# A second layer norm taken from the first one's statistics, and queries turned inside the cosine rounds

## The edit

`norm_turn` loses gain, shift and the statistics of its own result, and leaves mean, variance and inverse root in tiles of the caller. The second norm's factor is computed once from them: the mean of a normed row is zero and its variance is `var * rstd^2`. The rows of round 0 are multiplied and shifted at the start of the cosine block; those of the next round inside steps 1 to 4 of a round. TensorE turns them at step 5 (`LATE`) through the banks of the values, ScalarE copies them out. The loops over rounds of VectorE and GpSimd are written out.

```diff
-            norm_turn(nc, m, sems, "_query", m.resid, rows, m.xT, leave_moments=True)
-            norm_turn(nc, m, sems, "_qn", rows, rows, qnT, gains[:, 0, :], gains[:, 1, :])
+            stats = [sb2("query_" + n, [P, TILES]) for n in ("mean", "var", "rstd")]
+            again = sb2("query_again", [P, TILES])
+            norm_turn(nc, m, sems, "_query", m.resid, rows, m.xT, kept_stats=stats)
...
                 def queries(n):
+                    pe.wait_ge(s["v_kept"], START + turned_no(n // BATCH, n % BATCH // 2))
...
+                def turn_queries(it):
+                    pe.wait_ge(s["normed"], START + it + 1)
+                    for j in range(TURNS):
+                        number = turned_no(it, j)
+                        if number > 2:
+                            pe.wait_ge(s["v_kept"], START + number - 2)
+                        for ch in range(DC):
+                            for i in range(2):
+                                tr = nc.tensor.transpose(psV[:, (number - 1) % 2, (ch * 2 + i) * P:(ch * 2 + i + 1) * P],
+                                                         rows[:, (2 * j + i) * SEQ_TILES + it, ch * P:(ch + 1) * P], m.ident[:])
+                        tr.then_inc(s["v_made"], 1)
...
                 for n in range(BATCH):
                     keys(n)
+                turn_queries(0)
                 queries(0)
                 queries(1)
                 for it in range(SEQ_TILES):
...
+                    for l in range(BATCH):
+                        n = it * BATCH + l
                         if it < SEQ_TILES - 1:
+                            if l == LATE:
+                                turn_queries(it + 1)
                             keys(n + BATCH)
...
+                def keep_turned(it):
+                    for j in range(TURNS):
+                        number = turned_no(it, j)
+                        act.wait_ge(s["v_made"], START + number)
+                        for i in range(2):
+                            at = (2 * j + i) * SEQ + it * P
+                            op = nc.scalar.copy(qnT[:, :, at:at + P], psV[:, (number - 1) % 2, :].rearrange("p (c i n) -> p c i n", c=DC, i=2)[:, :, i, :])
+                        op.then_inc(s["v_kept"], 1)
...
+                def gain_row(it, l):
+                    i = l * SEQ_TILES + it
+                    nc.vector.scalar_tensor_tensor(rows[:, i, :], rows[:, i, :], again[:, i:i + 1], gains[:, 0, :], ALU.mult, ALU.mult)
+
+                def shift_rows(it):
+                    some = rows[:].rearrange("p (l i) d -> p l i d", i=SEQ_TILES)[:, :, it, :]
+                    v.drain()
+                    nc.vector.tensor_tensor(some, some, gains[:, 1:2, :].to_broadcast((P, BATCH, D)), ALU.add).then_inc(s["normed"], 1)
...
+                for l in range(BATCH):
+                    gain_row(0, l)
+                shift_rows(0)
+                v.wait_ge(s["norm"], START + 16)
+                for it in range(SEQ_TILES):
+                    v.wait_ge(s["kept"], START + BATCH * (it + 1))
+                    for l in range(BATCH):
+                        score(it, l)
+                        if it < SEQ_TILES - 1 and 1 <= l < LATE:
+                            gain_row(it + 1, 2 * l - 2)
+                            gain_row(it + 1, 2 * l - 1)
+                            if l == LATE - 1:
+                                shift_rows(it + 1)
+                        if l >= 3:
+                            moments(nc, m, (l - 3) * SEQ_TILES + it, rows)
+                        if l >= 2:
+                            collect(it, l - 2)
```

More of the change, by code:

```diff
@@ L52 @@
          'active', 'made', 'y_free', 'y_kept', 'back0', 'back1', 'back2', 'back3', 'summed'],
- 'cos': ['v_made', 'v_kept', 'sum_made', 'loaded', 'built', 'made', 'kept', 'scored', 'mixed', 'summed', 'multiplied', 'asked', 'norm'],
+ 'cos': ['v_made', 'v_kept', 'sum_made', 'loaded', 'built', 'made', 'kept', 'scored', 'mixed', 'summed', 'multiplied', 'asked', 'normed', 'shares', 'roots', 'norm'],
  'tail': ['small', 'w_loaded', 'normed', 'turned', 'moved', 'projected', 'added_out', 'vars', 'root', 'centred', 'logits', 'read',
@@ L187, in norm_stats, with norm_turn @@
     nc.vector.tensor_tensor(var, var, m2e, ALU.add)
-def norm_turn(nc, m, sems, tag, src, keep, xT, gain=None, shift=None, leave_moments=False):
+def norm_turn(nc, m, sems, tag, src, keep, xT, kept_stats=None):
     vars_ready, root, rows_ready, turned, moved = m.norm_sems
@@ L198, in norm_turn @@
     m.norms += 1
-    WIDE = 8
     with ExitStack() as c:
-        mean = c.enter_context(nc.sbuf_tensor("ln_mean" + tag, [P, TILES], F32))
-        var = c.enter_context(nc.sbuf_tensor("ln_var" + tag, [P, TILES], F32))
-        rstd = c.enter_context(nc.sbuf_tensor("ln_rstd" + tag, [P, TILES], F32))
+        mean, var, rstd = kept_stats or [c.enter_context(nc.sbuf_tensor("ln_" + n + tag, [P, TILES], F32)) for n in ("mean", "var", "rstd")]
         ring = None
@@ L222, in _ @@
                 op = nc.vector.tensor_scalar(row(i), src[:, i, :], mean[:, i:i + 1], rstd[:, i:i + 1], ALU.subtract, ALU.mult)
-                if i % G == G - 1 and gain is None:
+                if i % G == G - 1:
                     op.then_inc(rows_ready, 1)
[L225 to L239, removed]
         @block.tensor
@@ L1634, in cos_attention @@
             block = c2.enter_context(nc.Block())
+            TURNS = BATCH // 2
+            LATE = 5
+            turned_no = lambda it, j: j + 1 if it == 0 else TURNS + (it - 1) * (BATCH + TURNS) + BATCH + j + 1
+            value_no = lambda it, l: TURNS + it * (BATCH + TURNS) + l + 1
             @block.sync
@@ L1644, in projection @@
                     it, l = n // BATCH, n % BATCH
+                    at = l * SEQ + it * P
                     for ch in range(DC):
-                        nc.tensor.matmul(out, src[:, ch, bass.ds(l * SEQ + it * P, P)], W[:, x, ch, :], start=(ch == 0), stop=False)
+                        nc.tensor.matmul(out, src[:, ch, at:at + P], W[:, x, ch, :], start=(ch == 0), stop=False)
                     return nc.tensor.matmul(out, m.ones3[:], m.bias_parts[:, x, :], start=False, stop=True)
@@ L1657, in queries, with values @@
                     projection(0, psQ[:, n % 2, 0:D], qnT, n).then_inc(s["asked"], 1)
+                def turn_queries(it):
[9 more added lines that the diff above has]
+                        tr.then_inc(s["v_made"], 1)
+                def values(it, l):
+                    number = value_no(it, l)
+                    pe.wait_ge(s["v_kept"], START + number - 2)
+                    projection(2, psV[:, (number - 1) % 2, 0:D], m.xT, it * BATCH + l).then_inc(s["v_made"], 1)
                 for n in range(BATCH):
                     keys(n)
+                turn_queries(0)
                 queries(0)
@@ L1663, in _ @@
                 for it in range(SEQ_TILES):
[L1664 to L1668, removed]
+                    for l in range(BATCH):
+                        values(it, l)
+                    for l in range(BATCH):
+                        n = it * BATCH + l
                         if it < SEQ_TILES - 1:
+                            if l == LATE:
+                                turn_queries(it + 1)
                             keys(n + BATCH)
@@ L1689, in keep_keys @@
                     nc.scalar.activation(K[:, it % 2, l, :], psK[:, n % 2, 0:D], ACT.Relu).then_inc(s["kept"], 1)
+                def keep_turned(it):
[6 more added lines that the diff above has]
+                        op.then_inc(s["v_kept"], 1)
+                act.wait_ge(s["shares"], START + 1)
+                nc.scalar.activation(again[:], again[:], ACT.Sqrt, bias=m.eps[:]).then_inc(s["roots"], 1)
                 for n in range(BATCH):
                     keep_keys(n)
+                keep_turned(0)
                 for it in range(SEQ_TILES):
@@ L1695, in _ @@
                         act.wait_ge(s["mixed"], START + BATCH * it)
-                    for n in range(it * BATCH, (it + 1) * BATCH):
-                        act.wait_ge(s["v_made"], START + n + 1)
-                        nc.scalar.copy(V[:, n % BATCH, :], psV[:, n % 2, 0:D]).then_inc(s["v_kept"], 1)
+                    for l in range(BATCH):
+                        number = value_no(it, l)
+                        act.wait_ge(s["v_made"], START + number)
+                        nc.scalar.copy(V[:, l, :], psV[:, (number - 1) % 2, 0:D]).then_inc(s["v_kept"], 1)
                     if it < SEQ_TILES - 1:
-                        for n in range((it + 1) * BATCH, (it + 2) * BATCH):
-                            keep_keys(n)
+                        for l in range(BATCH):
+                            if l == LATE:
+                                keep_turned(it + 1)
+                            keep_keys((it + 1) * BATCH + l)
             @block.gpsimd
             def _(pool):
-                with pool.Fori(0, SEQ_TILES) as it:
```

(43 more changed lines are left out.)

## The computation

```python
def _ln(x, g, b, eps=1e-05):
    mu = jnp.mean(x, axis=-1, keepdims=True)
    var = jnp.mean((x - mu) ** 2, axis=-1, keepdims=True)
    return (x - mu) * jax.lax.rsqrt(var + eps) * g + b
qn = _ln(query, g1, b1)
q = jax.nn.relu(_phm(qn, qA, qS, qb))
k = jax.nn.relu(_phm(query, kA, kS, kb))
v = _phm(query, vA, vS, vb)
# attention over the 8 positions of axis 0 with cosine weights, each output divided by its sum
attn = attn + qn
out = _ln(attn, g2, b2)
return _phm(out, oA, oS, ob) + out
...
h = h + _L1_attn_ref(_layernorm(h, axis=-1), ...)
```

## Baseline

| | before |
|---|---|
| median of three runs | 3418.54 us |
| the profiled execution's own time | 3415.74 us |
| its span in the profile | 3413.9 us |
| mean granted TensorE clock | 0.849 |
| VectorE busy | 2361.4 us (69%) |
| TensorE matmul busy | 2674.2 us (78%) |
| GpSimd busy | 479.5 us (14%) |

### Profiler output for the unedited kernel

The page is one execution under the profiler, slowest core; times in us unless marked ns, Lnnn a source line. Parts: engine busy times, 40 slices in busy tenths (PEclk is TensorE's granted clock), DMA queues, the critical chain, the costliest instruction groups (busy, mean ns, idle before and its releaser), DMA issues. The chain is left out here.

```text
span 3413.9 us, 50652 instructions
## 1 busy us (share of the span) xinstructions
PE 2674.2 (78%) x12743; PEld 1585.1 (46%) x12880; DVE 2361.4 (69%) x8033; ACT 1713.4 (50%) x4263; POOL 479.5 (14%) x641
## 2 busy tenths in 40 slices
PE   5776577877777877777777775689989689868999
PEld 3454233333333333333333333568878556645665
DVE  3544899999999999999999985411212877884342
ACT  2221887888888888878888870112212210101221
POOL 3111000000000000000000000063563024420000
PEclk9776687888888888888888987579999789988999
DMA  1222310110111111111011103134654100000000
GB/s 25 93 80 93 62 49 27 47 49 25 49 31 43 44 30 49 41 33 47 27 49 41 26 11 111 36 138 148 207 176 156 67 1 1 1 29 7 13 13 19
DMA packets 131770, 186.87 MB, mean 55 GB/s; under 512 B 23851, under 2 KB 100098, under 8 KB 126355
## 3 DMA queue, kind: packets, MB, share of 16 engines
q1 hardware_dynamic: 118019, 125.14, 12.5%
q0 software_dynamic: 13456, 58.89, 5.1%
HBM read 126.92 MB, written 68.32 MB: 57 GB/s over the span
## 5 line engine op out<-in xcount | busy, mean ns | idle before, releaser
L705 ACT ACTIVATE sgn<-X,nthr 128x512 bf16<-128x512 f32 x1024 | 723.0, 707 | 109.2 <-DVE nthr L902 107.5
L569 PE MATMUL psS_at<-k_ring,q_ring 128*128 (+1 forms) x959 | 418.7, 489 | 231.1 <-DVE Z L1013 117.4
L569 PEld LDWEIGHTS psS_at<-k_ring,q_ring 128*128 (+1 forms) x1024 | 105.8, 108 | 641.9 <-issue 551.5
L712 ACT ACTIVATE PT<-psT_at 128x512 f32<-128x512 f32 x512 | 289.9, 589 | 186.3 <-PE psT_at L621 179.6
L705 ACT ACTIVATE sgn<-X,thr 128x512 bf16<-128x512 f32 x512 | 363.1, 712 | 14.0 <-DVE X L813 12.4
L813 DVE TENSOR_SCALAR_CACHE_REDUCE X<-psS_at 128x512 f32<-128x512 f32 x512 | 336.6, 686 | 42.9 <-PE psS_at L569 28.9
L806 DVE TENSOR_SCALAR_CACHE_REDUCE M<-X,thr 128x512 bf16<-128x512 f32 x512 | 359.7, 741 | 0.0
L597 PE MATMUL psS_at<-M,push 128*128 128x512 bf16 x512 | 223.5, 437 | 128.3 <-DVE Z L973 127.9
L615 PE MATMUL psT_at<-turn,Z 128*128 128x128 bf16 x2048 | 244.2, 254 | 39.8 <-ACT PT L712 20.1
L615 PEld LDWEIGHTS psT_at<-turn,Z 128*128 128x128 bf16 x2048 | 187.4, 116 | 166.6 <-issue 80.4
L618 PE MATMUL psT_at<-maxT,pick 24*128 24x128 bf16 x2048 | 237.2, 246 | 0.0
(11 more groups left out here) (360 smaller groups left out, 4956.4 us busy)
## 6 DMA issues: line engine op xcount, KB each, us to landing
q_ring<-q_parts SPq DMA_DIRECT2D x256, 64.0 KB, 2.3
k_ring<-k_parts SPq DMA_DIRECT2D x256, 64.0 KB, 2.2
moe_in<-empty_row SPq DMA_DIRECT2D x32, 314.4 KB
group_rows<-moe_in SPq DMA_DIRECT2D x39, 258.0 KB, 5.2
v_rows<-v_stage SPq DMA_DIRECT2D x8, 1024.0 KB, 4.3
v_now<-v_rows SPq DMA_DIRECT2D x32, 256.0 KB, 3.3
moe_rows<-moe_out SPq DMA_DIRECT2D x8, 1024.0 KB, 8.5
q_parts<-parts SPq DMA_DIRECT2D x16, 384.0 KB, 2.6
```

The lines of the kernel that those rows point to most:

```text
L569: return nc.tensor.matmul(psS[:, i, :], flat(ring[0][:, bass.ds(r, 1), i * P:(i + 1) * P]), flat(ring[1][:, bass.ds(r, 1), :]), start=True ...
L705: nc.scalar.activation(sgn[:, 1 if which else 0, ST * u + i, :], X[:, held, ST * u + i, :], ACT.Sign, bias=bias, accum_out=cnt[:, which, S ...
L712: nc.scalar.activation(PT[:, u, j, :], psT[:, j % 2, :], ACT.Exp).then_inc(s["exped"], 1)
```

## Expected

VectorE was taken to set the pace inside the rounds. The terms 38 - 15 - 3 + 2 gave 22 us faster, lowered to 17 for possible mix waits; predicted 3402 us, range 3386 to 3440.

## On the chip

About level: a run takes 0.33% more time than it did.

The changed kernel takes 3426.29 us (median of 9 runs, 3424.84 to 3431.76) against 3416.84 us before (9 runs, 3409.46 to 3421.42): ratio 1.0033, 95% interval 1.0024 to 1.0041. It is slower by about 9.5 us, and above the 3402 us predicted. The profiled execution after took 3425.87 us, its span is 3424.3 us, its mean granted clock 0.846.

What follows compares the result with a forecast made beforehand.

Steps and rivals of the forecast that it cites:

- what is removed ahead of the rounds counts in full, 38 us: Before the cosine rounds nothing overlaps: 36 us for the second norm, 6 for statistics, about 4 given back, 38 gained.
- 42 estimated: Cosine block's earlier start: 36 us for the removed second norm plus 6 us for the first norm's 32 statistics operations.
- The turning of the first round, charged with 4 us: Behind the eight keys, the first round's 16 transposes and their copies come before the first query, about 4 us back.
- VectorE sets the pace in the rounds: Inside the rounds VectorE is the limit: a step takes 6.66 us from last operation to last operation, nearly all busy.
- the work added in the rounds costs 16 us: Three rounds: 15 us for VectorE's row operations and wide adds, 3 for transposes and restarted pipeline, unrolled loops return 2.
- only the wide addition might meet a mix: In the rounds, if only the wide add meets GpSimd's mix, three 3.4 us waits turn 22 faster into 12; 17 taken.
- The rival: GpSimd gets between each step's two row operations: twelve 3.4 us waits, 41 us, 3438 us; slower by over 0.3%: chance 0.30.

Runs made afterwards that it cites:

- a control: Changed kernel with keys projected through one bank and gain and shift copied once into the freed PSUM bank, read by nothing: 3425.32 us, ratio 1.0026 to the kernel before.

## Review

### Why the prediction was wrong

The main cause of the outcome: inside the rounds, VectorE issues two operations with two SBUF inputs right where GpSimd starts its mix of 3.68 us, and the second waits for the mix to end (3.90 us instead of 0.48). Twelve such pairs take 4.30 us instead of 0.87, about 41 us on the engine that sets the pace. With gain and shift read from PSUM, nothing else changed from a control that took 3425.32 us with both in SBUF, the kernel took 3385.79 us. That is 0.9915 (0.9899 to 0.9932) of the kernel before: the change as such is a gain, and the meeting of the two engines turns it into a loss of 9.5 us.

- **That what is removed ahead of the rounds counts in full, 38 us:** right, and too small. From the first row of the norm to the first score there are 27.9 us instead of 74.1, so 46.2 us. The cosine block begins 44.8 us earlier by that count (42 estimated). The turning of the first round, charged with 4 us, put 2.4 us between the last key and the first query. That was more than made good by the eight keys' matmuls, which take 10.1 instead of 13.9 us, so that first key to first score is 13.97 us after and 15.32 before. In the trace before, TensorE's granted clock was 0.50, the level of 1.2 GHz, from 2753.6 to 2761 us, behind a stretch in which it idled between bursts of transposes (2718 to 2753.6 us: busy 15.2 of 35.6 us, granted 0.60). After, it was 1.00, the level of 2.4 GHz, from 2711 to 2725 us. The forecast had no term for this.
- **That VectorE sets the pace in the rounds:** right within the steps. Sixteen such pairs added to the kernel before, with no other work, cost 69.3 us, their whole 4.3 us each. At the end of each round VectorE waits for TensorE's last sums instead, but for the same time before and after (26.4 and 26.2 us in all).
- **That the work added in the rounds costs 16 us (15 for VectorE's operations, 3 for TensorE's turning, 2 back for the loops):** near in the sum, by luck in its parts. With the waits gone through PSUM the rounds take 276.1 us against 262.8 before, 13.3 us more. VectorE's operations come to about 16 us (a step with a pair takes 7.77 instead of 6.99 us, a wide addition 2.3 us). The turning added nothing to VectorE's waits for TensorE's sums, and the written-out loops returned more: VectorE's gaps over 0.15 us inside the rounds, those waits left out, fell from 5.2 to 0.7 us. One wait of 1.4 us for a mix came in besides.
- **That only the wide addition might meet a mix, for which 5 us were taken off (22 to 17):** this is the step that failed. The sum charged the twelve pairs of row operations only their plain pace, nothing for the mix, and gave no reason for it. In the runs each pair waited, 3.43 us at a time. The wide additions took 2.29 us throughout, because the row operations ahead of them had already waited the mix out (in the first round the mix ends at 2777.77 us, the pair at 2778.05, and the addition starts at 2778.13). The forecast saw the pair start just as a mix starts, and had the price, since a product of two SBUF tensors had taken 3.64 us under a mix in the trace before. In that trace two more such products met a mix inside the rounds, and they waited too (1.72 and 1.69 us instead of 0.29); none slipped through. The forecast named twelve waits of 3.4 us, 41 us, as the way to the other side, but held that case less likely than row operations that run back to back. The runs show that way: the first operation runs, GpSimd's mix, asked for meanwhile, comes next (3.85 us in the record instead of 3.68, by its start during the first operation), and the second operation of VectorE comes last. The rival had the mechanism and the 41 us right. Its total, 19 us slower, was too much by the terms that it shared with the forecast, since more was won ahead of the rounds (46.2 for 38) and the added work cost less (13.3 for 16).

Summed with what the traces show, 46.2 won, 13.3 for the work and 41 for the waits give 8.1 us slower, against 9.5 by the medians. The two profiled executions are 10.4 us apart, of which 2.2 us lie ahead of the changed code.

The Trainium skill, "SBUF — State Buffer", section "Who interferes with whom", states that a VectorE instruction with two SBUF inputs contends with a GpSimd instruction that reads SBUF, and that the port pair that the two engines share is an exclusive lock. The traces agree: 4.30 us for two instructions with both inputs in SBUF, 0.87 us with one of them in PSUM, under the same mix. The section also states that issue order decides who blocks. That holds too, read for each instruction alone: the mix starts at 2762.72 us, behind the first of the two and ahead of the second at 2762.95, and it is the second that waits.

That TensorE was the limit, the strongest rival after the result, is excluded. Its clock was lower (0.86 against 1.00 granted from 2900 to 2960 us) and its sums waited 40.1 us for VectorE, but VectorE waited no longer for TensorE than before, and with all of TensorE's work in place the time fell by 39.5 us when VectorE's waits went. The waits of the sums were a consequence: they fell with it to 5.5 us.

Moving the row operations ahead of the product with the cosines, with operands as in the change, gave 3393.39 us. It removes the twelve waits as well. It is 7.6 us above the version with PSUM, mainly since VectorE then waits 31.8 instead of 26.2 us for TensorE's sums at the ends of the rounds; the rounds take 282.1 us against 276.1. With VectorE's waits for the mixes gone, TensorE is close behind there.

### What to carry to other kernels

Before work is moved into a loop whose slots look free, look at what GpSimd starts at that very place: several short VectorE operations with two SBUF inputs, right behind the signal that releases a long GpSimd operation, waited it out here, once for each group. Put a constant operand into PSUM if a bank is to be had, or put the operations where GpSimd has just finished; both kept the gain here (3385.79 and 3393.39 us against 3426.29). When a trace has shown such a wait once, charge it at every meeting, unless rows show that the short ones slip through.

### What the runs showed of the hardware that was not expected

- Of two VectorE operations in a row with two SBUF inputs, GpSimd's operation got in between each time that it was asked for during the first: in 12 of 12 pairs of the changed kernel (each took 4.29 or 4.30 us instead of 0.87, 41 us in all) and in 16 of 16 pairs added to the kernel before.
- A VectorE operation with one SBUF input can wait likewise. In the changed kernel the maximum with 1e-6 over 128x16 elements, which takes 0.17 us elsewhere, took 3.60 us when it came 0.11 us behind the start of a mix:

```profile
2736.82 3.68 POOL L1735 TENSOR_TENSOR cos_mix<-cos_v,cos_a 128x2048 f32<-128x2048 f32 x1 [99.15 <-ACT cos_v L1719]
2736.93 3.60 DVE L1769 TENSOR_SCALAR cos_den<-cos_den 128x16 f32<-128x16 f32 x1
```

The same page and section of the Trainium skill list `tensor_scalar` among the operations that can enter a two-port mode and then contend with GpSimd. The row agrees with that, though it does not show the mode. The reductions of the products (2.29 us), the statistics (0.42), and the additions and products with one input in PSUM (0.40 and 2.28) ran beside a mix at their plain length, as behind the mix that starts at 2787.49 us in the changed kernel.
